# Expert passes in units of two tiles instead of groups of four

**Trace summary.** How to read it: one execution, slowest core, us unless ns; L and a number is a source line. 1 busy time by engine, 2 the same in 40 slices (tenths; PEclk the granted TensorE clock), 3 DMA queues, 4 the chain that set the end, 5 groups by cost and what they waited for, 6 DMA issues and landing times. The chain is left out here.

```text
span 936.3 us, 16059 instructions
## 1 busy us (share of the span) xinstructions
PE 686.6 (73%) x4429; PEld 452.6 (48%) x4430; DVE 448.5 (48%) x1083; ACT 359.0 (38%) x788; POOL 416.3 (44%) x435
## 2 busy tenths in 40 slices
PE   3789999999986978788842287777772687676750
PEld 2224434434443655555531266666661566565650
DVE  1156765765576289888897232332321132322220
ACT  0043445344443334444321154444441354444430
POOL 2000000000000033777777367777777277777774
PEclk9999999999997979989875599899987798989995
DMA  9996768977900681222222345555551433433320
GB/s 174 187 186 119 129 126 148 175 127 125 177 1 1 107 185 40 74 77 75 78 74 74 105 131 163 162 149 164 150 151 43 127 87 104 110 100 106 100 69 5
DMA packets 118119, 104.99 MB, mean 112 GB/s; under 512 B 27470, under 2 KB 111893, under 8 KB 118088
## 3 DMA queue, kind: packets, MB, share of 16 engines
q1 hardware_dynamic: 99400, 74.26, 39.7%
q0 software_dynamic: 17888, 30.19, 9.4%
q10 hardware_dynamic: 800, 0.16, 0.2%
HBM read 70.96 MB, written 35.74 MB: 114 GB/s over the span
## 5 line engine op out<-in xcount | busy, mean ns | idle before, releaser
L1342 POOL DMA_INDIRECT routed_rows<-cx x144 | 140.9, 978 | 61.6 <-issue 39.9
L1346 POOL DMA_INDIRECT out_dram<-cx x144 | 141.4, 982 | 59.4 <-issue 40.8
L711 POOL DMA_INDIRECT routed_rows<-rows x128 | 127.5, 996 | 83.0 <-DVE rows L1009 45.0
L702 POOL MEMSET nW<- 128x256 f32 x1 | 0.3, 312 | 305.9 <-POOLq L242 305.9
L1455 DVE TENSOR_TENSOR chid<-cgl,ch 128x512 f32<-128x512 f32 (+1 forms) x74 | 49.8, 673 | 174.4 <-ACT cgl L1379 174.3
L448 PE MATMUL tok<-xb,M 128*64 128x512 f32 x512 | 123.6, 618 | 12.2 <-DMA xb<-in_x_dram 12.2
L1511 PE MATMUL ct<-cst,cx 128*128 128x128 f32 x288 | 51.2, 304 | 101.1 <-DMA cx<-routed_rows 101.0
L1379 ACT ACTIVATE cgl<-ch,cx 128x128 f32<-128x128 f32 x288 | 82.6, 369 | 49.0 <-PE ch L1519 48.5
L1530 PE MATMUL cyp<-w3s,chT 128*128 x576 | 94.8, 314 | 8.9 <-issue 5.0
L1530 PEld LDWEIGHTS cyp<-w3s,chT 128*128 128x128 f32 x576 | 80.0, 214 | 24.0 <-issue 23.2
L1518 PE MATMUL ch<-w12h,cxT 128*128 x288 | 86.4, 329 | 4.9 <-issue 3.0
(11 more groups left out here) (228 smaller groups left out, 1147.7 us busy)
## 6 DMA issues: line engine op xcount, KB each, us to landing
cx<-routed_rows SPq DMA_DIRECT2D x288, 99.0 KB, 2.1
xb<-in_x_dram SPq DMA_DIRECT2D x32, 576.0 KB, 9.5
xb<-in_x_dram SPq DMA_DIRECT2D x32, 512.0 KB, 9.4
routed_rows<-pad SPq DMA_DIRECT2D x2, 1683.0 KB, 17.6
routed_rows<-cx POOLq DMA_INDIRECT x144
out_dram<-cx POOLq DMA_INDIRECT x144
xb<-in_x_dram SPq DMA_DIRECT2D x32, 64.0 KB, 9.4
w<-in_L_ffn_w_dram SPq DMA_DIRECT2D x4, 512.0 KB, 10.4
```

The lines of the kernel that those rows point to most:

```text
L711: pool.indirect_dma_start(out=xs[0], out_offset=bass.IndirectOffsetOnAxis(ap=rows[r][:, t, SLOT:SLOT + 1].bitcast(U32), axis=0), in_=rows[ ...
L1342: pool.indirect_dma_start(out=xs[1], out_offset=bass.IndirectOffsetOnAxis(ap=xt[j][:, t, NEXT:NEXT + 1].bitcast(U32), axis=0), in_=xt[j][: ...
L1346: pool.indirect_dma_start(out=out_rows, out_offset=bass.IndirectOffsetOnAxis(ap=xt[j][:, t, ID:ID + 1].bitcast(U32), axis=0), in_=xt[j][:, ...
```

**Old kernel.**

| what | value |
|---|---|
| median of 3 runs | 937.27 us (936.9 to 941.22) |
| the profiled execution | 938.14 us, span 936.3 us |
| TensorE busy | 686.6 us (73%) |
| VectorE busy | 448.5 us (48%) |
| GpSimd busy | 416.3 us (44%) |
| ScalarE busy | 359.0 us (38%) |
| granted TensorE clock, mean | 0.887 of full speed |

**Reference program.**

```python
probs = jax.nn.softmax(logits, axis=-1)
top_probs, top_idx = jax.lax.top_k(probs, 2)
top_probs = top_probs / jnp.sum(top_probs, axis=-1, keepdims=True)
dispatch = jnp.sum(jax.nn.one_hot(top_idx, n_experts) * top_probs[..., None], axis=-2)
h1 = jnp.einsum('bsd,edh->bseh', x, w1)      # d 64, h 128, 16 experts
h2 = jnp.einsum('bsd,edh->bseh', x, w2)
hidden = jax.nn.silu(h1) * h2
expert_out = jnp.einsum('bseh,eho->bseo', hidden, w3)
return jnp.einsum('bseo,bse->bso', expert_out, dispatch)   # added to h
```

**Change tried.** A work unit has two tiles instead of four, and the ring has 12 load buffers of half the size, so that it still holds 24 tiles. There are three PSUM buffers for the first products (`HP`) instead of two. TensorE's step for unit n is now: transpose back n, first products of n+2, transpose rows of n+3, second products of n; it was: second products of n-1, transpose back n, first products of n+1, transpose rows of n+2. VectorE's step weighs and adds unit n after the gate of n+1. The special code for a pass's first group is gone: the steps start at n = -3. GpSimd's loop covers all units, with the same two kinds of scatter as before.

```diff
-GT = 4
+GT = 2
 GROUPS = NTILES // GT
-DEPTH = 6
+DEPTH = 12
 FIRST = 3
-TURNS = (GROUPS - 2 - FIRST) // DEPTH
+TURNS = (GROUPS - 3 - FIRST) // DEPTH
...
-        HP = [ps(f"ch{c}", a, (128, GT, 2 * HID)) for c in range(2)]
+        HP = [ps(f"ch{c}", a, (128, GT, 2 * HID)) for c in range(3)]
...
-        x_first = sem("c_first")
...
         def steps(step):
 
             for pick in range(PICKS):
-                step.begin(pick, Group(pick, 0, 0))
-                for n in range(1, FIRST):
-                    step(Group(pick, 0, n))
+                for n in range(-3, FIRST):
+                    step(Unit(pick, 0, n))
                 with step.eng.Fori(0, TURNS, 1) as it:
                     for u in range(DEPTH):
-                        step(Group(pick, it, FIRST + u))
-                for n in range(FIRST + TURNS * DEPTH, GROUPS + 1):
-                    step(Group(pick, 0, n))
+                        step(Unit(pick, it, FIRST + u))
+                for n in range(FIRST + TURNS * DEPTH, GROUPS):
+                    step(Unit(pick, 0, n))
...
@@ scalar: step @@
                     if at.exists():
                         at.done(act, "T2")
...
                         act.copy(hT[:, at.j % 2, :], T2B[:, :]).then_inc(s["hT"], 1)
                     nxt = at.back(-1)
                     if nxt.exists():
+                        k = nxt.j % 2
                         nxt.done(act, "H")
                         nxt.back(2).done(act, "hid")
-                        silu(nxt, slice(0, GT)).then_inc(s["gl"], 1)
-                    nxt = at.back(-2)
+                        for t in range(GT):
+                            last = act.activation(gl[:, k, t * HID:(t + 1) * HID], HP[nxt.j % 3][:, t, 0:HID], ACT.Silu,
+                                                  scale=xt[nxt.j][:, t, ROOT:ROOT + 1])
+                        last.then_inc(s["gl"], 1)
+                    nxt = at.back(-3)
                     if nxt.exists():
                         nxt.done(act, "T1")
                         nxt.back(2).done(act, "H")
                         act.copy(xT[:, nxt.j % 2, :], T1B[:, :]).then_inc(s["xT"], 1)
@@ vector: step @@
-                    last = at.back(1)
-                    if last.exists() and not (isinstance(last.it, int) and last.n == 0):
-                        last.done(dve, "Y")
-                        weigh(last, slice(0, GT)).then_inc(s["wy"], 1)
-                        last.done(dve, "wy")
-                        add(last, slice(0, GT)).then_inc(s["y"], 1)
                     nxt = at.back(-1)
                     if nxt.exists():
...
+                        dve.tensor_tensor(hid[:, k, :].rearrange("p (t h) -> p t h", h=HID),
+                                          gl[:, k, :].rearrange("p (t h) -> p t h", h=HID), HP[nxt.j % 3][:, :, HID:], ALU.mult
+                                          ).then_inc(s["hid"], 1)
+                    if at.exists():
+                        k = at.j % 2
+                        at.done(dve, "Y")
...
+                        dve.tensor_tensor(part, YP[k][:, :, 0:D], w, ALU.mult).then_inc(s["wy"], 1)
+                        at.done(dve, "wy")
+                        dve.tensor_tensor(acc, acc, part, ALU.add).then_inc(s["y"], 1)
@@ tensor: step @@
-                    last = at.back(1)
-                    if last.exists() and not (isinstance(last.it, int) and last.n == 0):
-                        cols = weights(0, last)
-                        last.done(pe, "hT")
-                        last.back(2).done(pe, "y")
-                        down(last, cols, every)
                     if at.exists():
                         at.done(pe, "hid")
-                        last.done(pe, "hT")
-                        turn_back(at, every)
-                    nxt = at.back(-1)
+                        at.back(1).done(pe, "hT")
+                        for t in range(GT):
+                            mm = pe.transpose(T2B[:, t * 128:(t + 1) * 128], hid[:, at.j % 2, t * 128:(t + 1) * 128], ident)
+                        mm.then_inc(s["T2"], 1)
+                    nxt = at.back(-2)
                     if nxt.exists():
+                        k = nxt.j % 2
                         cols = weights(2, nxt)
                         nxt.done(pe, "xT")
-                        nxt.back(2).done(pe, "hid")
-                        up(nxt, cols, every)
-                    nxt = at.back(-2)
+                        nxt.back(3).done(pe, "hid")
+                        if isinstance(nxt.it, int) and nxt.n < FIRST + 2 and nxt.pick == 0:
+                            pe.wait_ge(s["wlo"], nxt.n + 1 if nxt.n <= FIRST else NE // 2)
+                        for t in range(GT):
+                            lhs = xT[:, k, t * 128:(t + 1) * 128]
+                            pe.matmul(HP[nxt.j % 3][:, t, :], lhs, w12h_f[:, bass.ds(cols[t], 2 * HID)], start=True, stop=False)
+                            mm = pe.matmul(HP[nxt.j % 3][:, t, :], lhs, w12l_f[:, bass.ds(cols[t], 2 * HID)], start=False, stop=True)
+                        mm.then_inc(s["H"], 1)
+                    nxt = at.back(-3)
                     if nxt.exists():
-                        nxt.loaded(pe)
+                        nxt.landed(pe, x_in)
                         nxt.back(1).done(pe, "xT")
-                        turn_in(nxt, every)
+                        for t in range(GT):
+                            mm = pe.transpose(T1B[:, t * 128:(t + 1) * 128], xt[nxt.j][:, t, 0:2 * D], ident)
+                        mm.then_inc(s["T1"], 1)
+                    if at.exists():
+                        k = at.j % 2
+                        cols = weights(0, at)
+                        at.done(pe, "hT")
+                        at.back(2).done(pe, "wy")
+                        for t in range(GT):
+                            mm = pe.matmul(YP[k][:, t, :], hT[:, k, t * 128:(t + 1) * 128], w3s[:, bass.ds(cols[t], 128)],
+                                           start=True, stop=True)
+                        mm.then_inc(s["Y"], 1)
```

More of the change, by code:

```diff
@@ L1261, in phase_c @@
         PASS = 16 * GT * (GROUPS // DEPTH)
[L1262 to L1266, removed]
+        class Unit:
             def __init__(self, pick, it, n):
@@ L1276, in back @@
             def back(self, k):
-                return Group(self.pick, self.it, self.n - k)
+                return Unit(self.pick, self.it, self.n - k)
             def exists(self):
@@ L1282, in done, with landed @@
             def done(self, eng, name):
[L1283 to L1293, removed]
+                if not isinstance(self.it, int) or self.n >= 0 or self.pick:
+                    eng.wait_ge(s[name], self.g + (1 + self.pick * GROUPS))
+            def landed(self, eng, sems):
                 if not isinstance(self.it, int):
-                    eng.wait_ge(sems[self.j], self.it * (16 * GT) + count)
+                    eng.wait_ge(sems[self.j], self.it * (16 * GT) + (self.turn + 1) * 16 * GT)
                 elif self.turn >= 0:
[L1297 to L1301, removed]
+                    eng.wait_ge(sems[self.j], (self.turn + 1) * 16 * GT)
         def steps(step):
             for pick in range(PICKS):
-                step.begin(pick, Group(pick, 0, 0))
-                for n in range(1, FIRST):
-                    step(Group(pick, 0, n))
+                for n in range(-3, FIRST):
+                    step(Unit(pick, 0, n))
                 with step.eng.Fori(0, TURNS, 1) as it:
                     for u in range(DEPTH):
-                        step(Group(pick, it, FIRST + u))
-                for n in range(FIRST + TURNS * DEPTH, GROUPS + 1):
-                    step(Group(pick, 0, n))
+                        step(Unit(pick, it, FIRST + u))
+                for n in range(FIRST + TURNS * DEPTH, GROUPS):
+                    step(Unit(pick, 0, n))
         with nc.Block() as block:
@@ L1324, in load @@
                     for t, row in enumerate(first_rows):
-                        early = isinstance(at.it, int) and at.n == 0 and t < HALF
-                        sp.dma_start(xt[at.j][:, t, :], xs[at.pick][bass.ds(row, 128), :]).then_inc(x_first if early else x_in[at.j], 16)
+                        sp.dma_start(xt[at.j][:, t, :], xs[at.pick][bass.ds(row, 128), :]).then_inc(x_in[at.j], 16)
                 for pick in range(PICKS):
@@ L1331, in _, with send @@
                     for n in range(DEPTH):
-                        load(Group(pick, 0, n))
+                        load(Unit(pick, 0, n))
                     with sp.Fori(0, GROUPS // DEPTH - 1, 1) as it:
                         for j in range(DEPTH):
-                            load(Group(pick, it, DEPTH + j))
+                            load(Unit(pick, it, DEPTH + j))
             @block.gpsimd
             def _(pool):
-                def send(at, t):
+                def send(at):
                     j = at.j
[L1341 to L1348, removed]
@@ L1350, in _ @@
```

(125 more changed lines are left out.)

**Forecast.** The prediction took GpSimd's scatters, 144 x 1.28 = 184 us a pass, as the bound. Each pass's filling would gain 5.7 - 2.5 - 1.5 = 1.7 us, so 937.3 - 3.4 = about 934 us, range 927 to 944.

**Effect.** The edit cost 3.1% of the run time.

The changed kernel takes 966.7 us (median of 4 runs, 964.95 to 968.11) against 937.51 us for the kernel before: ratio 1.0309, 95% interval 1.0283 to 1.0335. It is 29 us slower. Its profiled execution took 965.9 us, with a span of 963.9 us.

What follows compares the result with a forecast made beforehand.

Steps and rivals of the forecast that it cites:

- GpSimd's 1.28 us a tile: Steady part of both passes: GpSimd starts one scatter per tile, 0.97 us long after 0.30 us of issue, every 1.28 us.
- 184 us each pass: Floor of a pass, 144 scatters x 1.28 us, said to stay under the change.
- The terms of the filling: Start of each pass: 5.7 us over the floor, less 2.5 and 1.5 us, gains 1.7 us a pass.
- a first sum 2.5 us later: Start of a pass: more products and transposes stand before the first unit's second product, delaying its sum some 2.5 us.
- 1.5 us lost behind it: After a pass's first sum: units come about as fast as their scatters, so perhaps 1.5 us is lost.
- a gain of 3.4 us in all: Both passes together: 1.7 us gained in each, taking 937.3 us to about 934 us.
- The step that failed: Behind the filling: a two-tile unit every 2.0 to 3.6 us, by the clock, against 2.55 us of scatters.
- The forecast's own warning: Units over 2.55 us starve GpSimd: 0.1 us on 144 units adds 14 us, 948 us; slower by over 0.5%: chance 0.22.

**Why the prediction was wrong.**

It forecast about 934 us and the kernel took 966.7.

The main cause: the changed kernel is no longer bound by GpSimd's scatters but by the rate at which TensorE gets through its own instructions. A unit of two tiles takes it 2.76 to 2.85 us, while two scatters take 2.56 us. The two passes became 25.8 us longer from first to last scatter, of the 27.0 us by which the last scatter came later. What fills TensorE's step beside matrix work is control: two reads of weight offsets from a table, and waits that stand as instructions of their own. A unit of two tiles has as many of both as a group of four had, so the count per tile doubled. The reads are the larger part. The trace has 288 reads of two entries with a median of 0.548 us where it had 144 reads of four with 0.333 us, 167.4 us in all instead of 49.3; per two tiles that is 1.10 us instead of 0.33. The stand-alone waits went from 266 to 547; one costs 0.092 us in this stream (three added per unit: 1006.5 us, 39.8 us more), so they add about 0.2 us per two tiles. With three waits per unit taken out that earlier waits already cover, the kernel took 934.2 us; with the table reads taken out of the loop, all tiles then using the same weights, 932.3 us. Either is enough, as only 0.2 to 0.3 us a unit are missing. The same three waits added to each group of the kernel before changed nothing (935.6 against 934.6 us).

Point by point:

- That GpSimd's 1.28 us a tile bounds the steady part before, and 184 us each pass, was right. With the reads kept out of the loop the passes ran at 183.4 and 182.6 us from first to last scatter.
- The terms of the filling, the stretch until GpSimd has its first finished tiles, were near. Forecast were a first sum 2.5 us later, 1.5 us lost behind it, and a gain of 3.4 us in all. From the second pass's first load to its first scatter it takes 11.9 us instead of 10.2, 1.8 us more. With three waits fewer per unit hardly anything is lost behind it: 1.0 us in the first pass (184.0 us from first to last scatter, against 183.0 for 143 steps of 1.28). That kernel does the same computation and is 3.0 us faster than the kernel before (934.2 against 937.2), near the forecast gain. The changed kernel itself doesn't get it: it loses 20.5 and 14.3 us a pass behind its first scatter, where 1.5 were forecast.
- The step that failed: "a unit of two tiles should come every 2.0 to 3.6 us (by the clock) against 2.55 us of scatters, so little is lost behind it". The forecast gives no rows for the 2.0 us at full clock; they are near the matrix work alone (1.86 us busy a unit, 65.4 us from 600 to 700 us). The clock was at its full level there (1.00), and the unit still took 2.85 us. The term left out is TensorE's control instructions, the table reads above all: the profile counts them as not busy, and in the kernel before they hid behind matmuls of four tiles and behind waits for loads.
- The forecast's own warning came near: twice as many hand-overs between the engines, with TensorE at its lower clock, would stretch a unit over 2.55 us. It allowed 0.1 us a unit, for 948 us. The runs had 0.20 to 0.29 us, at the full clock. The hand-overs, as waits, are 0.2 us of it; the table reads, which no sentence of the forecast names, grew by 0.77 us per two tiles. The rest of both must have gone into what had been TensorE's waits for loads.
- Two rivals fell. A fixed price of each table read, which fewer and longer reads would save, is wrong: one read of four entries for two units made the kernel slower, 994.4 us, with reads of 1.03 us (median from 600 to 700 us). The new order of the steps with groups of four took 955.4 us, but mostly through longer fillings, with 0.2 us of issue gaps in 100 us where the changed kernel has 34.5 us.

The second pass of the changed kernel ran at 2.76 us a unit and the first at 2.85. The reads of the two passes differ too:

```profile
L1399 PEldq TENSOR_LOAD <-table x138: 533/564/839, 537.3 to 734.0; - x138
...
L1399 PEldq TENSOR_LOAD <-table x138: 532/546/632, 755.7 to 945.6; - x138
```

In the first pass they take 9.0 us more in all (means of 615 and 550 ns), enough for the 6.2 us between the passes.

The Trainium skill bears on two places. The Trainium skill's page "Advanced Engine Details and Errata", section "Network/Comms", puts the reading of a semaphore's value by a sequencer at 50 to 100 ns. The 92 ns per added wait instruction lie in that range. The Trainium skill's page "DMA: Bandwidth & Descriptors", section "Latency and other measured facts", gives a `tensor_load` a floor of about 600 ns and says that the compiler unrolls by four to spread it. The traces have less: a median of 548 ns for a read of two entries, and 333 ns for a read of four in the kernel before. The measurement decides.

Open: why a read of four entries takes 0.333 us in the kernel before and one of two 0.548 us in the changed kernel, and why the reads of the first pass are longer than those of the second; how much of the 994.4 us comes from the lower clock.

**What to carry to other kernels.**

Halving the tile group doubles every cost paid per group: waits, table reads, loop arithmetic. They appear nowhere as busy time, so before shrinking groups, add up an engine's instructions between two bursts, not only its busy rows, and compare the sum with the pace of the present bottleneck. The trace has their durations, if one asks for the source line of the read or the wait. A read's price can also change with the group: here a read of half as many entries took longer. "issue" gaps in front of operands that were ready long ago are the mark of such a stream, and a cheap remedy is to drop waits that earlier waits of the same engine already cover: here three lines were worth 32.5 us.

**What the hardware showed that was not expected.**

- A wait instruction whose conditions already hold cost TensorE's stream 0.092 us where that stream set the pace.
- The duration of a table read does not follow the number of its entries: 0.548 us for two (changed kernel), 0.333 us for four (kernel before), 1.03 us for four (one read for two units). These are medians.
- A kernel can be slower at a higher clock. With gaps of 0.35 to 0.62 us TensorE kept its full clock from 600 to 700 us (1.00) and the pass took 203.5 us; the kernel before had waits for loads of up to 2.1 us, a granted clock of 0.90 in that stretch, and took 187.1 us. With one read for two units, and gaps of 1.0 to 1.2 us, the clock was 0.81. The length of the gaps alone does not explain this: without table reads TensorE waited for loads for up to 2.4 us in that stretch, 36.6 us in all, at a clock of 0.99.
